# Graph attention and expert network on one core: weight norms for the experts' scales by another engine and another measure

### Which function is being tuned?

```python
x = x + gnn0(layernorm(x), adj, ...)      # softmax attention over the neighbours
x = x + ffn0(layernorm(x)[None], ...)[0]  # 64 experts' slots, top 2, capacity 256, shared w1, w2
x = x + gnn1(layernorm(x), adj, ...)      # mean over the neighbours, two 256x256 weights
x = x + ffn1(layernorm(x)[None], ...)[0]  # 8 experts with weights of their own, top 2

# ffn0, for the slots that are kept
h = gelu(buf @ w1.T + b1)
y = h @ w2.T + b2
# ffn1
h = einsum('bsd,edf->bsef', x, W1) + b1   # W1: 8 x 256 x 1024
a, g = split(h, 2, axis=-1)
out = einsum('bsef,efd->bsed', silu(a) * g, W2) + b2   # W2: 8 x 512 x 256
```

### What was edited?

Each expert's part of `eW1` is squared and summed on ScalarE (`activation` Square with `accum_out`) in place of a maximum of magnitudes on VectorE. The square stands in ScalarE's queue after the first half of a block's gelu work, in blocks 2 to 9, and the next load into that buffer waits for it. The four loads and squares of `eW2` are gone, and so is the square of the experts' first biases. The sum over partitions and what follows it handle one number in place of three. The factors `act_scale` and `y_back`, which no later stage of the kernel reads, are gone too.

```diff
-        peaks, e_sq, e_sums = sb("peaks", [P, E1, KD]), sb("e_sq", [P, E1 * KD + 5]), sb("e_sums", [P, E1])
-        eb1_rows = sb("eb1_rows", [P, E1 * 2 * F1 // P])
+        e_sq, e_sum = sb("e_sq", [P, E1]), sb("e_sum", [P, 1])
...
                     if slot == SUMS_AT:
                         pe.wait_ge(y_taken, NCH - 1)
-                        pe.wait_ge(e_squared, 5)
-                        pe.wait_ge(e_scaled, 1)
-                        nc.tensor.matmul(psY[NCH % 2][:, 0:E1 * KD + 5], unit[:, :], e_sq[:, :], start=True,
+                        pe.wait_ge(e_squared, E1)
+                        nc.tensor.matmul(psY[NCH % 2][:, 0:E1], unit[:, :], e_sq[:, :], start=True,
                                          stop=True).then_inc(e_summed, 1)
...
-            def expert_load(n):
-                if n < 2:
-                    act.wait_ge(w_lo, n + 1)
-                elif n < E1 + 2:
-                    act.wait_ge(e_peaked, n - 1)
+            def expert_load(e):
+                if e < 2:
+                    act.wait_ge(w_lo, e + 1)
                 else:
-                    act.wait_ge(e_squared, n - E1)
-                to = held[n % 2][:, :, :].rearrange("p k n -> p (k n)")
-                if n < E1:
-                    source = dram["eW1"][:, n, :]
-                else:
-                    source = dram["eW2"][:, 2 * (n - E1):2 * (n - E1) + 2, :, :].rearrange("p e k d -> p (e k d)")
-                act.dma_start(to, source).then_inc(e_in[n % 2], 16)
-
-            def second_square(m):
-                n = E1 + m
-                act.wait_ge(e_in[n % 2], 16 * (n // 2) + 16)
-                flat = held[n % 2][:, :, :].rearrange("p k n -> p (k n)")
-                nc.scalar.activation(flat, flat, ACT.Square,
-                                     accum_out=e_sq[:, E1 * KD + m:E1 * KD + m + 1]).then_inc(e_squared, 1)
+                    act.wait_ge(e_squared, e - 1)
+                act.dma_start(held[e % 2][:, :, :].rearrange("p k n -> p (k n)"),
+                              dram["eW1"][:, e, :]).then_inc(e_in[e % 2], 16)
+
+            def expert_square(e):
+                act.wait_ge(e_in[e % 2], 16 * (e // 2) + 16)
+                flat = held[e % 2][:, :, :].rearrange("p k n -> p (k n)")
+                nc.scalar.activation(flat, flat, ACT.Square, accum_out=e_sq[:, e:e + 1]).then_inc(e_squared, 1)
...
-            act.wait_ge(eb1_in, 16)
-            nc.scalar.activation(eb1_rows[:, :], eb1_rows[:, :], ACT.Square,
-                                 accum_out=e_sq[:, E1 * KD + 4:E1 * KD + 5]).then_inc(e_squared, 1)
...
                 if c == 1:
                     expert_load(0)
                     expert_load(1)
-                if 3 <= c < 3 + E1:
+                if 2 <= c < 2 + E1:
+                    expert_square(c - 2)
+                if 3 <= c < 1 + E1:
                     expert_load(c - 1)
-                if c == 10:
-                    second_square(0)
-                if c == 11:
-                    second_square(1)
-                    expert_load(10)
-                if c == 12:
-                    expert_load(11)
                 gelu(c, 2)
...
-                if slot == 4 * NCH:
-                    second_square(2)
-                if slot == 4 * NCH + 2:
-                    second_square(3)
...
-            def expert_peak(e):
-                dve.wait_ge(e_in[e % 2], 16 * (e // 2) + 16)
-                v.tensor_reduce(peaks[:, e, :], held[e % 2][:, :, :].rearrange("p a b -> p (a b)").rearrange(
-                    "p (k n) -> p k n", k=KD), AX_X, ALU.max, apply_absolute_value=True).then_inc(e_peaked, 1)
...
-                if 2 <= c < 2 + E1:
-                    expert_peak(c - 2)
                 row_work(4 * c + 1)
                 gelu_lo(c, 2)
```

More of the change, by code:

```diff
@@ L718, in capacity_ffn @@
         eps = sb("eps", [P, 1])
-        peaks, e_sq, e_sums = sb("peaks", [P, E1, KD]), sb("e_sq", [P, E1 * KD + 5]), sb("e_sums", [P, E1])
-        eb1_rows = sb("eb1_rows", [P, E1 * 2 * F1 // P])
-        e_roots, e_floor, e_rec, e_reach = (sb(n, [P, 3]) for n in ("e_roots", "e_floor", "e_rec", "e_reach"))
+        e_sq, e_sum = sb("e_sq", [P, E1]), sb("e_sum", [P, 1])
+        e_root, e_floor, e_rec = (sb(n, [P, 1]) for n in ("e_root", "e_floor", "e_rec"))
         e_in = [sem(f"c_ein{u}") for u in range(2)]
-        e_peaked, e_squared, e_summed = sem("c_epeak"), sem("c_esq"), sem("c_esum")
-        e_rooted, e_scaled, eb1_in = sem("c_eroot"), sem("c_escale"), sem("c_eb1")
+        e_squared, e_summed = sem("c_esq"), sem("c_esum")
+        e_rooted, e_scaled = sem("c_eroot"), sem("c_escale")
         wsn_in, wsn_hi, wsn_lo, wsn_scaled = sem("c_wsn"), sem("c_wsnhi"), sem("c_wsnlo"), sem("c_wsnscale")
@@ L760, in _ @@
                 sp.dma_start(bias2[:, n, :], dram[b]).then_inc(wsn_in, 16)
-            sp.dma_start(eb1_rows[:, :], dram["eb1_rows"]).then_inc(eb1_in, 16)
             sp.dma_start(t["Wg"][:, :, :], dram["Wg"].rearrange("(k p) n -> p k n", p=P)).then_inc(later_in, 16)
@@ L1062, in _ @@
                 row_work(slot)
-                if slot == 4 * NCH:
-                    second_square(2)
-                if slot == 4 * NCH + 2:
-                    second_square(3)
                 if slot == SUMS_AT + 2:
-                    act.wait_ge(e_scaled, 2)
-                    nc.scalar.activation(e_roots[:, :], e_sums[:, 0:3], ACT.Sqrt).then_inc(e_rooted, 1)
+                    act.wait_ge(e_scaled, 1)
+                    nc.scalar.activation(e_root[:, :], e_sum[:, :], ACT.Sqrt).then_inc(e_rooted, 1)
         @block.vector
@@ L1139, in row_work @@
                     row_moments(i)
-            def expert_peak(e):
-                dve.wait_ge(e_in[e % 2], 16 * (e // 2) + 16)
-                v.tensor_reduce(peaks[:, e, :], held[e % 2][:, :, :].rearrange("p a b -> p (a b)").rearrange(
-                    "p (k n) -> p k n", k=KD), AX_X, ALU.max, apply_absolute_value=True).then_inc(e_peaked, 1)
             def expert_sums():
-                total = psY[NCH % 2]
                 dve.wait_ge(e_summed, 1)
[L1149 to L1156, removed]
+                v.tensor_reduce(e_sum[:, :], psY[NCH % 2][:, 0:E1], AX_X, ALU.max).then_inc(e_scaled, 1)
@@ L1158, in expert_scales @@
             def expert_scales():
-                first, second, reach = slice(0, 1), slice(1, 2), slice(2, 3)
                 dve.wait_ge(e_rooted, 1)
[L1161 to L1178, removed]
+                v.tensor_scalar(e_floor[:, :], e_root[:, :], TINY, None, ALU.max).then_inc(e_scaled, 1)
@@ L1180, in weight_scales @@
+                dve.wait_ge(e_scaled, 2)
+                v.reciprocal(e_rec[:, :], e_floor[:, :]).then_inc(e_scaled, 1)
+                v.tensor_scalar(t["w_unscale"][:, :], e_floor[:, :], 1.0 / (FULL * H_SCALE), None, ALU.mult).then_inc(e_scaled, 1)
+                dve.wait_ge(e_scaled, 4)
+                v.tensor_scalar(t["w_scale"][:, :], e_rec[:, :], FULL, None, ALU.mult).then_inc(e_scaled, 1)
             def weight_scales():
@@ L1324, in _ @@
                     v.tensor_tensor(gate[:, :], kept[:, :], rz[:, :], ALU.mult).then_inc(gate_ready, 1)
-            v.tensor_tensor(e_sq[:, 0:E1 * KD], peaks[:, :, :].rearrange("p e k -> p (e k)"),
-                            peaks[:, :, :].rearrange("p e k -> p (e k)"), ALU.mult).then_inc(e_scaled, 1)
             for slot in range(4 * NCH, SLOTS):
@@ L1923, in gnn_program @@
         attention(nc, t, dram)
-        for name in ("HN_scale", "w_unscale", "act_scale", "y_back"):
+        for name in ("HN_scale", "w_unscale", "w_scale"):
             t[name] = sb(name, [P, 1])
-        t["w_scale"] = sb("w_scale", [P, 2])
         t["share"] = [sb(f"part{k}", [P, T]) for k in range(2)]
@@ L1989 @@
         "eW2": np.ascontiguousarray(a["L1_ffn_W2"].reshape(E1, KF, P, D).transpose(2, 0, 1, 3)),
-        "eb1_rows": np.ascontiguousarray(a["L1_ffn_b1"].reshape(P, -1)),
         "eb1": full(a["L1_ffn_b1"], (P, E1, 2 * F1)),
```

### What did one profiled run look like?

How to read it: one execution, slowest core, us unless ns; L and a number is a source line. 1 busy time by engine, 2 the same in 40 slices (tenths; PEclk the granted TensorE clock), 3 DMA queues, 4 the chain that set the end, 5 groups by cost and what they waited for, 6 DMA issues and landing times. The chain is left out here.

```text
span 1239.2 us, 23376 instructions
## 1 busy us (share of the span) xinstructions
PE 1042.0 (84%) x7664; PEld 829.2 (67%) x7665; DVE 832.6 (67%) x1827; ACT 618.6 (50%) x725; POOL 210.9 (17%) x226
## 2 busy tenths in 40 slices
PE   4768999999999699789986999991299999999930
PEld 3448888888889589578744888880166666666620
DVE  7469999999995556876662566752355556555626
ACT  2659999999993576458731121210133333333300
POOL 1000000000000000017781045433011121111210
PEclk9899999999999699899997999995699999999975
DMA  9937777777720312112107999951811111111127
GB/s 285 283 123 220 230 227 218 235 215 248 212 69 2 106 69 69 68 69 87 51 1 175 201 197 242 227 117 56 334 48 55 51 51 55 51 55 51 51 90 257
DMA packets 71978, 168.92 MB, mean 136 GB/s; under 512 B 7697, under 2 KB 57744, under 8 KB 65392
## 3 DMA queue, kind: packets, MB, share of 16 engines
q1 hardware_dynamic: 47120, 92.99, 24.1%
q0 software_dynamic: 12464, 40.14, 14.7%
q10 hardware_dynamic: 12336, 35.00, 7.9%
HBM read 144.92 MB, written 45.35 MB: 154 GB/s over the span
## 5 line engine op out<-in xcount | busy, mean ns | idle before, releaser
L586 PE MATMUL PS<-G,PT 128*128 128x256 f16 x2028 | 229.6, 273 | 0.0
L586 PEld LDWEIGHTS PS<-G,PT 128*128 128x128 f16 x2028 | 198.4, 98 | 22.4
L1450 PE MATMUL sum<-H,adjTh 128*128 128x257 f16 x676 | 154.7, 276 | 11.6 <-DMA adjTh<-adjT_dram 11.6
L1452 PE MATMUL sum<-H,adjTh 128*128 128x256 f16 x676 | 154.7, 276 | 0.0
L1823 DVE SCALAR_TENSOR_TENSOR hb<-ePsH,w_unscale,eb 128x1024 f32<-128x1024 f32 x59 | 75.7, 1284 | 89.8 <-PE ePsH L1744 89.8
L1744 PE MATMUL ePsH<-W,xT_hi 128*128 x472 | 122.7, 383 | 4.7 <-DVE xT_lo L1814 4.7
L1780 ACT ACTIVATE xT_hi<-ePsX 128x256 f16<-128x256 f32 x59 | 22.6, 384 | 180.4 <-PE ePsX L1733 180.4
L1764 PE MATMUL ePsY<-W,actT 128*128 x472 | 111.6, 380 | 0.2 <-issue 0.2
L573 PE MATMUL PS<-ident,probs 128*128 128x128 f32 x676 | 89.7, 280 | 22.8 <-DVE PT L434 21.1
L434 DVE SCALAR_TENSOR_TENSOR PT<-PS,PT 128x1024 f16<-128x1024 f32 x104 | 103.4, 1015 | 4.4 <-ACT PT L283 4.4
L1719 POOL DMA_INDIRECT results_dram<-ys,place x59 | 56.8, 962 | 277.5 <-DVE ys L1840 273.0
(11 more groups left out here) (284 smaller groups left out, 1822.2 us busy)
## 6 DMA issues: line engine op xcount, KB each, us to landing
adjf<-adj_dram SPq DMA_DIRECT2D x26, 1664.0 KB, 8.1
slot_rows<-blank SPq DMA_DIRECT2D x26, 1028.0 KB
adjTh<-adjT_dram POOLq DMA_DIRECT2D x26, 832.0 KB, 9.5
W<-eW_dram ACTq DMA_DIRECT2D x12, 1024.0 KB, 4.9
d_stage<-eW_dram ACTq DMA_DIRECT2D x8, 1024.0 KB, 7.5
xs<-slot_rows SPq DMA_DIRECT2D x59, 128.5 KB, 2.1
results<-results_dram ACTq DMA_DIRECT2D x12, 512.0 KB, 10.4
eb<-eb_dram SPq DMA_DIRECT2D x1, 4096.0 KB, 13.8
```

What stands on the lines that cost most here:

```text
L586: mm = nc.tensor.matmul(acc[u][:, 0:D], left, right, start=(j == 0 and n == 0), stop=(j == T - 1 and n == 2))
L1450: nc.tensor.matmul(acc[u][:, 0:D + 1], left, H[:, j, 0:D + 1], start=(j == 0), stop=False, skip_group_check=True)
L1452: mm = nc.tensor.matmul(acc[u][:, 0:D], left, H[:, j, D + 2:2 * D + 2], start=False, stop=(j == T - 1), skip_group_check=True)
```

### What were the times without the change?

| What | Before |
|---|---|
| median of 3 runs | 1240.36 us |
| profiled execution, its own time | 1240.98 us |
| its span | 1239.2 us |
| TensorE (PE) busy | 1042.0 us (84%) |
| VectorE (DVE) busy | 832.6 us (67%) |
| ScalarE (ACT) busy | 618.6 us (50%) |
| GpSimd (POOL) busy | 210.9 us (17%) |
| mean granted clock of TensorE | 0.93 |

### Did it help?

Run time went down by 0.54%.

| What | Before | After |
|---|---|---|
| median of 7 runs each | 1239.25 us (1237.11 to 1242.32) | 1233.02 us (1231.27 to 1234.94) |
| profiled execution, its own time | 1240.98 us | 1232.19 us |
| its span | 1239.2 us | 1230.4 us |
| first gelu of `capacity_ffn` to first instruction of the next stage | 437.76 to 656.94 = 219.2 us | 437.18 to 648.42 = 211.2 us |

The ratio is 0.9946, with a 95% interval of 0.9931 to 0.9961: 6.2 us won in the medians, and by the interval between 4.8 and 8.6 us. The two traces differ by 8.8 us in span, and 7.9 us of that lie in the one stage that the change touches.

What follows compares the result with a forecast made beforehand. TensorE was taken to bound the routed feed-forward stage, except in blocks 4 to 6, where it waits for VectorE. 6.8 (waits) + 2.8 (clock) - 0.5 (squares) = 9.1 us, so 1231.3 us from 1240.4, range 1227.0 to 1236.5.

Steps and rivals of the forecast that it cites:

- Waits of TensorE: Blocks 4 to 6: each of TensorE's three waits for VectorE shrinks by one 2.28 us reduction, 6.8 us in all.
- The lower clock: After the three waits: shorter waits give back over a third of 7.0 us, 2.8 us, mostly after first and third.
- The squares on ScalarE: Blocks 2 to 9: eight squares mostly fit ScalarE's gaps (8.14 us in block 6); 0.5 us allowed for a new wait.
- The fuller blocks: Blocks 8 and 9: ScalarE is fuller and also loads tables; a new TensorE wait is covered by the 0.5 us allowed.
- What goes later in the stage: Blocks 10, 11 and the tail: four squares gone, with missing loads and a shorter scale chain, are worth little.
- What is won before block 8: Gains before block 8 reach the end: GpSimd's row work starts when the gate is ready, the next stage after a barrier.
- The squares would have cost 15.3 us: Opposite case: ScalarE's order sets the pace in all eight blocks, 8 x 1.91 us, time 1248.9 us; chance of slower 0.03.

### Why the direction was right and the size too large

**Main cause.** The change is faster because it takes three reductions of 2.28 us off VectorE in blocks 4, 5 and 6 of the routed feed-forward stage (`capacity_ffn`). There VectorE also ranks experts, and TensorE waits for it. With three such reductions put back the kernel took 1240.65 us, the time of the kernel before (ratio 1.0001, 0.9987 to 1.0014). With only these three left out of the kernel before, it took 1229.09 us against 1239.5 us in the same set of runs, 10.4 us less. The full change won 6.2 us (1239.25 to 1233.02 us), since the squares that ScalarE does in their place give a part back: without them the changed kernel took 1230.23 us. The intervals of these last two overlap (ratios 0.9931 to 0.9961 and 0.9905 to 0.9947 against the kernel before), so the price of the squares rests on the traces: 2.3 us of the stage.

**Waits of TensorE, forecast 3 x 2.28 = 6.8 us.** The prediction took each of TensorE's three waits for VectorE to shrink by one reduction. Right in kind, a little large. With the three reductions gone and no square in the way, the waits fell from 12.4 to 6.5 us, by 5.9 us. In block 4 the wait fell by 2.02 us (3.75 to 1.73), because with the reduction gone VectorE had to wait 0.21 us for ScalarE. In block 6 it fell by 2.20 us. In block 5 it fell by 1.72 us, to 3.80 us in the changed kernel as well. No run isolates the reason, but the timelines show one. Before, TensorE was at half clock behind its wait in block 4, and VectorE then idled 1.08 us for ScalarE:

```profile
507.68 0.75 DVE L1095 SCALAR_TENSOR_TENSOR c_G_lo<-c_G,c_g_scale,c_G_hi 128x512 f16<-128x512 f32 x1 [1.08 <-ACT c_G_hi L1000]
```

After, it did not. From the end of the first wait to the end of the second it was 17.69 us before (501.60 to 519.29) and 14.45 us after (499.86 to 514.31). Of these 3.24 us, 1.52 us are TensorE's own work, which had lost 1.4 us at the lower clock before and lost none after, and only 1.72 us are wait. In the changed kernel itself the three waits shrank by 5.3 us.

**The lower clock, forecast 2.8 us given back.** The prediction expected shorter waits to give back "more than a third" of 7.0 us, mostly behind the first and third wait. The mechanism was right, and the place: before, the granted clock fell from full to half, 2.4 to 1.2 GHz, at each of the three waits, and in the changed kernel only at the second. The size had no working behind it. The 7.0 us count whole windows of 20 us, TensorE's idle time in them too; its busy time at the lower clock lost 5.84 us. In the changed kernel it lost 2.76 us, so 3.1 us came back, close to the forecast. In the kernel with only the three reductions left out it lost 1.41 us, and 4.4 us came back. With one reduction put back in block 6 the wait there grew by 2.2 us but the stage by 3.7 us: the other 1.5 us are the clock.

**The squares on ScalarE, allowed 0.5 us.** This is the step that failed. The prediction read one gap of ScalarE, 8.14 us in block 6, and said that blocks 4 and 5 have similar ones. A square stands ahead of a block's second pair of gelus (ScalarE's activations of the hidden layer), and it is hidden if ScalarE would have idled in front of them for as long. In the trace before, these gelus in blocks 4 and 5 are:

```profile
490.04 1.02 ACT L992 ACTIVATE c_G<-c_psH,c_b,c_w_back 128x256 f32<-128x256 f32 x2 [0.99 <-PE c_psH L824]
505.94 1.02 ACT L992 ACTIVATE c_G<-c_psH,c_b,c_w_back 128x256 f32<-128x256 f32 x2 [6.42 <-PE c_psH L824]
```

Block 5 had 6.42 us to spare, but block 4 only 0.99 us, and the square with its accumulator takes 2.1 us. So the high half that VectorE needs came 0.8 us later, and TensorE's wait in block 4 was 2.34 instead of 1.73 us. The stretch at half clock in block 5 was longer as well. It cost 2.8 and 2.7 us of work in the two traces with a wait of 2.34 us in block 4 (the changed kernel, and it with one reduction put back in block 6), and 1.4, 1.7 and 1.4 us in the three with 1.73 us. That the later start made it longer is the likely reading; no run separates the two. Leaving out the square of block 4 alone took 1.8 us off the stage, leaving out all eight 2.3 us. The fuller blocks, of which the prediction did warn, cost less: the wait in block 9 went from 0.49 to 1.20 us, 0.7 us, and to 0.54 us with all squares left out.

A filled gap was no harm by itself. In six of the eight blocks (2, 3, 4, 7, 8 and 9) the gelu behind the square started only when the square ended, and only in blocks 4 and 9 did a wait of TensorE grow by it. In the other four its timeline after has no wait over 0.3 us. The Trainium skill, "TensorE: Matmul & The Clock Gate", section "Architectural detail: the array is 16× 32×32, not 1× 128×128", says that ScalarE and VectorE take their queues strictly in order; the trace agrees, as the gelu of block 4 started when the square ended, 0.8 us after its input was there.

**What goes later in the stage is worth little.** This was right. The kernel before with only three reductions left out keeps four loads, four squares and the longer chain of the scales, and its stage (208.6 us) is no longer than that of the changed kernel without its new squares (208.9 us).

**What is won before block 8 passes to the end.** Also right: the first work on GpSimd, at the gate, began 9.0 us earlier (552.41 to 543.39 us), and the next stage 8.5 us earlier (656.94 to 648.42 us). Of both, 0.6 us lie ahead of the first gelu. The 0.5 us in between are about what the wait in block 9 grew by.

**The sum.** Forecast 6.8 + 2.8 - 0.5 = 9.1 us. With the terms as the traces have them it is 5.3 + 3.1 - 0.7 = 7.7 us, where the squares' share in block 4 and in the clock is already inside the first two terms. The stage shrank by 7.9 us in the traces and the medians differ by 6.2 us, with an interval of 4.8 to 8.6 us. The profiled execution lay 1.7 us above its median before and 0.8 us below it after.

Misses on both sides partly cancelled. Without the squares the waits and the clock gave 5.9 + 4.4 = 10.3 us, more than the 6.8 + 2.8 = 9.6 us forecast, and the squares took 2.3 us in place of 0.5. Luck also helped the time: 1231.3 us was 1.7 us short of the measured 1233.02 us, though the gain was forecast 2.9 us too large, because the median before came out at 1239.25 us with more runs, where the prediction started from 1240.4. The squares would have cost 15.3 us if each had been on the path; one was for the most part, and cost 1.8 us.

### What carries over to other kernels?

Work that moves from a loaded engine to an idle one is free where the gap in front of the next instruction in its queue is as long as the work, or where nobody on the path waits for what it delays. Read that gap in every block that is on the path, not in one. In a block where the matmul engine waits, time taken off the vector engine's queue can come back as wait and as clock: one reduction of 2.28 us in block 6 was worth 2.2 us of wait and 1.5 us of work at half clock. A test of one part alone (here: only three of eight reductions left out) can show that the whole change is worth less than its best part.

### What did the runs show of the hardware?

The same wait of 3.15 us, for the same instruction of VectorE in block 6, was followed by half clock in one execution (one reduction put back in block 6: granted clock 0.52 and 0.63 in the next two windows of 2 us) and by full clock in another (three put back, in blocks 4 to 6: 1.00 in both). In the kernel before it was followed by half clock too. The wait of 2.34 us never brought the clock down in its two traces. Nor did one of 4.54 us at once: there the clock fell only after TensorE was back at work (1.00 in the 4 us of waiting, then 0.79 and 0.50). So the length of a wait alone doesn't tell whether the clock falls.

The Trainium skill, "TensorE: Matmul & The Clock Gate", section "What's actually happening", says that the monitor of the clock runs freely and doesn't reset when a kernel starts, so that the point at which the clock changes depends on where the first matmul lands. The traces are in keeping with it, though none shows the monitor: a wait of 3.80 us in block 5 was followed by stretches that cost 2.8 us of work in the changed kernel, and 1.4 to 1.7 us in the three kernels in which it ended 0.6 to 0.9 us earlier in the stage. A forecast can carry this term only as a range.
